# Places of the last mixture's second list given out in two parts, and new step orders on every engine

## The edit

The second list's places are given out in two parts: block 2 alone, then block 3, which first fills up the partly filled tiles of block 2 and then opens tiles of its own. `cnt`, `posn`, `tiles` and `disp` have a third step for it. GpSimd's constants for the middle attention are made in three steps of its lists instead of between them, the first mixture's scatters and first expert tiles are steps of the lists too, and a load loop of SyncE is written out. All lists have new orders.

```diff
+        PARTS = ((0, HB), (HB, HB + GB), (HB + GB, B))
...
             def scatter_rows(b):

                 h = b // HB
-                g.wait_ge(dve_front, after("posn.%d" % h))
+                g.wait_ge(dve_front, after("posn.%d" % part_of(b)))
...
+            def token_rows(b):

                 g.wait_ge(zero0_stored, 32)
-                g.wait_ge(dve_front, after("ps.0"))
-                for b in range(part * HB // 2, (part + 1) * HB // 2):
-                    scatter(b, 0)
+                g.wait_ge(dve_front, after("ps.%d" % (b // HB)))
+                scatter(b, b // HB)
...
-                    g.wait_ge(dve_front, after("qrope1.%d" % n))
+                    g.wait_ge(dve_front, after("qrope0.%d" % n, "qrope1.%d" % n))
...
                 elif kind == "posn":
                     v.wait_ge(pe_front, after("cnt.%d" % n))
...
+                    link(v.tensor_tensor(tot_e, eb(cum)[:, :, nb - 1], first, ALU.subtract))
+                    if n == 2:
+                        v.tensor_tensor(base_e, room_e, first, ALU.add)
+                        v.tensor_tensor(fill_e, fill_e, first, ALU.subtract)
+                        link(v.tensor_tensor(tot_e, tot_e, room_e, ALU.subtract))
+                        v.tensor_tensor(eb(tot), eb(off), in_e(base_e), ALU.is_lt)
...
+                    if n == 2:
+                        link(v.tensor_tensor(fill_e, fill_e, base_e, ALU.subtract))
+                        v.tensor_tensor(eb(off), eb(off), in_e(base_e), ALU.add)
+                        link(v.tensor_tensor(eb(tot), eb(tot), in_e(fill_e), ALU.mult))
+                        link(v.tensor_tensor(off, off, tot, ALU.add))
...
 FRONT "DVE", its end
-            fprod0.3 qrope0.0 fprod1.3 qrope1.0 qsplit.0 fprod2.3 fadd.2 st2.2 qrope0.1 fprod3.3 qrope1.1 qnorm.2
-            fadd.3 st2.3 v0c.1 qrope0.2 v0c.2 qrope1.2 qnorm.3 qsplit.2 qrope0.3 v0c.3 qrope1.3
+            qrope1.0 fprod1.3 qnorm.1 qrope0.0 fprod2.3 qsplit.0 fprod3.3 qrope0.1 fadd.2 st2.2 fadd.3 st2.3
+            qrope1.1 qnorm.2 qnorm.3 v0c.1 v0c.2 qrope0.2 qrope0.3 qrope1.2 v0c.3 qrope1.3 qsplit.2
...
 WOVEN "DVE", its end
-            x4.7 x5.7 x6.7 x7.7 P0.7 lg.1 E0.7 N0.6 ta.0 tb.0 N1.6 ad.2 sa.2 sb.2 N0.7 nr.2 cc.0 ps.0 te.0
-            N1.7 hd.0 gc.0 lg.2 hd.1 ad.3 sa.3 sb.3 sd.0 sd.1 nr.3 hd.2 lg.3 sd.2 ta.1 tb.1 hd.3 cc.1 ps.1
-            te.1 sd.3 wt.0
+            P0.7 E0.7 ta.0 N0.6 ad.2 sa.2 sb.2 N1.6 tb.0 N0.7 nr.2 cc.0 ps.0 N1.7 hd.0 te.0 lg.2 ad.3 sa.3 sb.3
+            hd.1 nr.3 sd.0 sd.1 hd.2 lg.3 tc.0 tc.1 tc.2 sd.2 ta.1 tb.1 hd.3 cc.1 wt.0 ps.1 sd.3 te.1
...
 WOVEN "POOL"
-            c0.0 c1.0 c0.1 c1.1 c0.2 c1.2 c0.3 c1.3 c0.4 rs.0 c1.4 c0.5 c1.5 rs.1 c0.6 c1.6 c0.7 c1.7 rs.2
-            fa.0 rs.3 fb.0
+            ow.0 c0.0 c1.0 c0.1 ow.1 c1.1 c0.2 c1.2 c0.3 c1.3 c0.4 rs.0 c1.4 c0.5 rs.1 c1.5 c0.6 c1.6 c0.7 c1.7
+            rs.2 sc.0 sc.1 sc.2 rs.3 sc.3 sc.4 sc.5 sc.6 sc.7 sc.8 sc.9 sc.10 sc.11 sc.12 sc.13 sc.14 sc.15
...
 LATE "DVE", around the last attention's end
-            N0.5 P0.7 xb.1 E0.7 affv.1 disp.0 N1.5 posn.0 tiles.0 wx.0 wx.1 N0.6 wx.2 wx.3 N1.6 N0.7 N1.7 resid.2
-            stat3.2 resid.3 stat3.3 scale.2 xb.2 wx.4 wx.5 yx.0 scale.3 xb.3 yx.1 affv.2 wx.6 yx.2 affv.3 disp.1
-            wx.7 wx.8 asum.0 posn.1 yx.3 yx.4 tiles.1 yx.5 wx.9 yx.6 wx.10 wx.11 yx.7 tallc.0 yx.8 yx.9 capc.0 wx.12
+            x5.7 x6.7 x7.7 P0.7 N0.5 xb.1 E0.7 scale.1 affv.1 disp.0 N1.5 posn.0 N0.6 N1.6 tiles.0 wx.0 wx.1
+            N0.7 wx.2 wx.3 N1.7 resid.2 stat3.2 resid.3 stat3.3 scale.2 xb.2 wx.4 wx.5 yx.0 xb.3 scale.3 affv.2
+            disp.1 affv.3 disp.2 yx.1 yx.2 wx.6 wx.7 wx.8 wx.9 asum.0 posn.1 yx.3 yx.4 wx.10 wx.11 tiles.1
+            posn.2 tiles.2 yx.5 yx.6 wx.12 wx.13 wx.14 yx.7 tallc.0 yx.8 yx.9 wx.15 wx.16 wx.17 yx.10 wx.18
...
 LATE "POOL", its second half
-            split2.3 c1.1 c0.2 c1.2 c0.3 rstd3.0 c1.3 xnrm.0 c0.4 c1.4 c0.5 c1.5 rstd3.1 xnrm.1 c0.6 c1.6 c0.7 sr.0
-            sr.1 sr.2 c1.7 sr.3 sr.4 sr.5 sr.6 sr.7 rstd3.2 xnrm.2 rstd3.3 xnrm.3 yc.0 yc.1 yc.2 sr.8 sr.9 sr.10
-            sr.11 sr.12 sr.13 sr.14 sr.15 yc.3 yc.4 yc.5 yc.6 yc.7 yc.8 yc.9 yc.10 yc.11 yc.12 yc.13 yc.14 yc.15
+            c0.7 c1.7 sr.0 sr.1 sr.2 sr.3 sr.4 sr.5 sr.6 sr.7 rstd3.2 xnrm.2 rstd3.3 xnrm.3 yc.0 yc.1 yc.2 sr.8
+            sr.9 yc.3 yc.4 sr.10 sr.11 sr.12 sr.13 sr.14 sr.15 yc.5 yc.6 yc.7 yc.8 yc.9 yc.10 yc.11 yc.12 yc.13
```

## The program it belongs to

```python
x = x + _L0_attn_ref(_layernorm(x))     # gated linear recurrence, then a gated feed-forward net
x = x + _L0_xattn_ref(_layernorm(x), ctx, ctx, mask)      # attention, 16 heads of 8, rotary
x = x + _L0_ffn_ref(_layernorm(x))      # first mixture: 8 experts, 2 per token, and a shared one
x = x + _L1_attn_ref(_layernorm(x))     # attention of the 24 queries with the largest norm
x = x + _L1_xattn_ref(ctx, ctx, _layernorm(x), mask)      # attention, 16 heads of 8
x = x + _L1_ffn_ref(x)                  # last mixture: 8 experts, 1 per token, with a capacity
```

## Baseline

| What | Value |
| --- | --- |
| Time, median of 3 runs | 668.35 us (662.79 to 671.21) |
| Profiled execution's span | 669.6 us |
| TensorE matmul busy | 574.9 us (86%) |
| VectorE busy | 430.2 us (64%) |
| ScalarE busy | 314.4 us (47%) |
| GpSimd busy | 255.8 us (38%) |
| Chain that ended last, by engine | PE 53%, DVE 18%, issue 9%, DMA 7%, POOL 5%, ACT 5% |
| TensorE busy, 0 to 40 us / 120 to 160 us | 22.24 / 32.88 us of 40 |
| TensorE busy, 240 to 280 us | 33.17 us of 40 |
| TensorE busy, 560 to 580 us, granted clock | 16.81 us of 20, 0.61 |

### One profiled run, no edit

How to read it: one execution, slowest core, us unless ns; L and a number is a source line. 1 busy time by engine, 2 the same in 40 slices (tenths; PEclk the granted TensorE clock), 3 DMA queues, 4 the chain that set the end, 5 groups by cost and what they waited for, 6 DMA issues and landing times.

```text
span 669.6 us, 15181 instructions
## 1 busy us (share of the span) xinstructions
PE 574.9 (86%) x4774; PEld 424.8 (63%) x4774; DVE 430.2 (64%) x1183; ACT 314.4 (47%) x743; POOL 255.8 (38%) x399
## 2 busy tenths in 40 slices
PE   3779998789898887898988898999999997699892
PEld 1434445356676455898977677776666674498792
DVE  4889878654677567654663766658757674357762
ACT  2676432134545523353453376564454553574451
POOL 6763524300101157560743741423122025337542
PEclk9889999887999889798999899999999996799997
DMA  9995797873341002946321101271654401103222
GB/s 281 324 183 142 197 268 188 231 164 74 78 118 36 2 32 71 368 113 185 84 60 33 43 2 38 72 186 44 171 151 111 117 4 58 37 13 95 87 63 84
DMA packets 90477, 77.22 MB, mean 115 GB/s; under 512 B 11528, under 2 KB 83616, under 8 KB 87488
## 3 DMA queue, kind: packets, MB, share of 16 engines
q1 hardware_dynamic: 85296, 67.75, 38.0%
q0 software_dynamic: 3520, 7.25, 3.5%
q10 hardware_dynamic: 1584, 1.26, 0.6%
HBM read 42.06 MB, written 33.91 MB: 113 GB/s over the span
## 4 chain that ended last, share of the span: by engine, by line
PE 53%; DVE 18%; issue 9%; DMA 7%; POOL 5%; ACT 5%; SPq 2%; DVEq 1%; POOLq 0%; ACTq 0%
PE ps L1832 6%; PE ps L2154 4%; PE ps L2046 4%; PE ps L2033 4%; PE ps L2309 3%; PE ps L2266 3%; PE ps L2291 3%; PE ps L2165 3%; DMA f<-k_scr 2%; PE ps L2262 2%; PE ps L1828 2%; ACT wa L1164 2%; PE ps L2286 2%; PE ps L2106 2%; DMA stack<-x_scr 2%
## 5 line engine op out<-in xcount | busy, mean ns | idle before, releaser
L1627 DVE TENSOR_REDUCE negm<-ps 128x4 f32<-128x512 f32 x128 | 84.4, 688 | 35.0 <-PE ps L2266 29.7
L1164 ACT ACTIVATE wa<-ps 128x1024 f32<-128x1024 f32 x64 | 65.5, 1024 | 60.7 <-PE ps L2291 50.9
L2154 PE MATMUL ps<-nT,f 128*128 128x128 f32 x368 | 50.1, 286 | 1.7 <-DVE wb L1615 0.9
L2154 PEld LDWEIGHTS ps<-nT,f 128*128 128x128 f32 x368 | 46.8, 202 | 2.5 <-DVE wb L1615 1.2
L2309 PE MATMUL ps<-wa,f 128*32 128x128 f32 x1024 | 42.4, 291 | 4.1 <-POOL f L789 2.7
L1094 ACT ACTIVATE wa<-ps,row_sums 128x128 f32<-128x128 f32 x120 | 33.8, 375 | 24.0 <-PE ps L2033 23.9
L825 POOL DMA_INDIRECT x_scr<-y_tok,selT x32 | 31.9, 998 | 25.8 <-ACT stack L1145 11.1
L2046 PE MATMUL ps<-w_w,wa 128*128 x240 | 34.1, 288 | 2.6 <-ACT wa L1094 1.6
L1904 PE MATMUL ps<-identb 128*128 128x512 bf16 x72 | 29.5, 430 | 7.6 <-issue 2.7
L2266 PEld LDWEIGHTS ps<-stack 75*128 75x128 bf16 x352 | 27.6, 98 | 11.9 <-issue 1.5
L2266 PE MATMUL ps<-stack 75*128 75x128 bf16 x352 | 34.6, 221 | 0.0
(11 more groups left out here) (396 smaller groups left out, 1491.0 us busy)
## 6 DMA issues: line engine op xcount, KB each, us to landing
k_scr<-parts SPq DMA_DIRECT2D x48, 192.0 KB, 3.0
q_scr<-parts SPq DMA_DIRECT2D x48, 192.0 KB, 2.8
stack<-k_scr SPq DMA_DIRECT2D x11, 600.0 KB, 7.3
stack<-q_scr SPq DMA_DIRECT2D x11, 600.0 KB, 5.1
w_w<-in_w SPq DMA_DIRECT2D x2, 2048.0 KB
wb<-q_scr SPq DMA_DIRECT2D x5, 600.0 KB, 5.7
f<-k_scr SPq DMA_DIRECT2D x5, 600.0 KB, 8.1
x_scr<-sel SPq DMA_DIRECT2D x2, 1472.0 KB, 10.3
```

What stands on the lines that cost most here:

```text
L1164: link.release(act.activation(wa[:, u % 2, :], BF[u % 2], ACT.Exp, scale=SCALE), hWA.filled, hWA.at(stage, n * 4 + u), hB.freed)
L1627: v.tensor_reduce(negm[:, g4 * 4:g4 * 4 + 4, j], A[u % 2].rearrange("p (h k) -> p h k", h=4), AX.X, ALU.max, negate=True).then_inc(hA.free ...
L2154: last = mm(A[x % 2][:, c * S:(c + 1) * S], gu_of[x % NGU][:, c * S:(c + 1) * S], nT[:, k % 2, q * S:(q + 1) * S], start=True, stop=True)
```

## A guess before measuring

The prediction took TensorE's unchanged work, busy 86% of the span, as most of the time, with only hand-overs able to move. Its terms, 4.4 + 1 + 4 - 1 = 8.4 us gained, led to 660 us, range 647 to 671.

## Measured

The kernel now needs 9.5% more time.

The kernel became slower: 729.49 us (median of 4 runs, 725.22 to 731.79) against 666.21 us for the kernel before timed beside it, a ratio of 1.0946 with the interval 1.0881 to 1.1010. The forecast was 660 us with a range of 647 to 671.

The account below looks back on a forecast made before the run.

Parts of the forecast that it names:

- TensorE's work constant: Whole kernel: TensorE, busy 86% of the span, keeps the same work; only hand-overs where the chain leaves it can move.
- three hand-overs: Start of the first attention, first expert gather and end of the first list's places: 4.4, 1 and 4 us gained.
- Splits of the last two query blocks side by side: Start of the first attention: rotating block 3 before VectorE's split of block 2 lets both splits overlap, 4.4 us gained.
- First expert gather: Before the first expert tile: ten scatters stay ahead, but VectorE is ready sooner as copies move back, 1 us gained.
- The two normalisations behind the first list's places: End of the first list's places: both directly behind them, 2.7 us for the first, up to 5 the second, 4 counted.
- Added operations of the second part: Last mixture, called bound by TensorE: some fifteen more small VectorE operations, 1 us lost, no gain from earlier scatters.
- The rival that the prediction named: Added place arithmetic delays weight products for TensorE's last tiles and new orders open waits: 674 us; no separate chance given.

## Looking back

### Why the prediction was wrong

**Main cause.** The new step orders made the kernel slower, not the work that the change adds. With the orders of before put back and all the rest of the change kept, the kernel took 674.4 us instead of 729.5: 55.1 of the 63 us. Of them 28 us go with the lists ahead of the first attention (the changed kernel with only those put back took 701.4 us in one run) and 25 us with the lists of the two mixtures and the later attentions. With the new orders and the places in one part it took 723.1 us, still 8.8% slower than before. With the orders of before and the places in one part it took 663.8 us, so the rest of the rewriting costs nothing.

**How an order alone costs that much.** Each engine takes its steps in a fixed sequence and TensorE's outputs go to few banks. The new lists put steps of one kind one behind the other on VectorE: four weight copies, then 17 small operations of the places, then the output of tile 3. TensorE's product for tile 5 needs the bank of that output, and its own new list has only one hidden product and tile 4's output product to do between the two; it waited 5.55 us. In the kernel before VectorE took as long from the output of tile 2 to that of tile 3 (8.61 us, now 8.63), but TensorE's list had work to fill it and waited 0.75 us. Seven such waits in the last mixture make 18.4 us, where the kernel before had one of 0.8. Putting the tile steps of the first mixture back in alternation, spreading VectorE's steps of tiles 3 to 6 in the last and changing nothing else gave 711.5 us, 18.0 us back; in its profile the first mixture's tiles took 87.8 us instead of 95.2 and the last mixture's 91.8 instead of 99.0. So this cause is shown for 15 to 18 us of the 55. For the lists ahead of the first attention only the whole is shown, 28 us; that it is the same mechanism there (a recurrence product waiting 5.14 us for a bank whose reader stands behind a key split on VectorE) is read from the trace and was not tried by itself. Executions with the same lists differed by up to 9.7 us at the first expert tile (292.3 to 301.9 us), so single profiles don't fix these terms to the microsecond.

With the waits came a lower clock. After each of TensorE's three waits of over 5 us behind the first load (5.14, 5.25 and 5.55 us) the granted clock was 0.50, the lower of its two levels (1.2 GHz), at 57 to 67, 292.2 to 302 and 642.4 to 650 us. Between 40 and 80 us it was 1.00 in the kernel before, with 38.08 us busy, and 0.87 in the changed one, with 30.27 us busy; over the last mixture it was 0.94 and 0.89. There nearly the same matmuls (546 and 552) took 72.14 and 77.02 us of busy time, so about 5 of the 18 us lost in that stage are matmuls that ran longer.

**The step that failed.** The prediction held TensorE's work constant (its matmuls stayed, 4774 and 4778, though they ran 14.4 us longer), and then took three hand-overs as all that the new orders change, at 8.4 us gained in all. But every list of every engine was new; a hand-over that cost little in the old order cost 5 us in another, and none of those was counted. In place of the 8.4 us gained, the orders lost 55.1 us. Where the largest loss came, the 28 us that go with the lists ahead of the first attention, the prediction looked only at the last of VectorE's steps, the split of query block 2 and the rotation of block 3.

**Term by term.**

- *Splits of the last two query blocks side by side, 4.4 us gained.* They do run side by side, VectorE's from 145.43 and GpSimd's from 145.69. But everything ahead of them came later, TensorE's first score product by 20.7 us. Beside GpSimd's, VectorE's split took 5.56 us (145.43 to 150.99) instead of 3.62 (117.76 to 121.38), and VectorE's first score reductions, which stand behind it, started only at 151.25, so that TensorE waited 3.61 us. And there was little to gain: the first attention of the kernel before began at 124.01, without those queries, and TensorE's wait for their load, at 146.17, was 1.36 us. By that row the chain could give about 1.4 us, not 4.4.
- *First expert gather, 1 us gained.* The GpSimd step that the ten scatters stand behind came at 272.44 instead of 250.26, and from it to the first expert tile it took 26.4 us instead of 18.2. The scatters were not what came last: the shared expert's product on VectorE (292.21), behind weight copies and top-2 steps, was. In the kernel before it was so too: its first expert tile, at 268.45, came behind that product (262.51), and the load at 264.20 that the prediction took for the gate ended a wait of only 1.95 us, at 272.47. The copies that moved back, counted as a help, now stand ahead of the top-2 steps, and TensorE's wait for these grew from 1.79 to 5.25 us.
- *The two normalisations behind the first list's places, 4 us gained.* From the places' end (554.11 before, 591.42 after) the first normalisation came after 2.73 us instead of 4.13, so 1.4 us were gained, the second after 7.77 instead of 7.47, none. VectorE was free for it, but TensorE's list puts the sums that it needs later, behind scores and values of the next part; VectorE's row says what it waited for:

```profile
599.19 0.26 DVE L1685 RECIPROCAL rec<-ps 128x16 f32<-128x16 f32 x1 [4.46 <-PE ps L2361]
```

  Also, the prediction put the end of the places at 555.54, which is the end of the tile counts behind them.
- *Added operations of the second part, 1 us lost.* They cost 10.6 us in the old orders (674.4 against 663.8 us with one part). VectorE's busy time in the last mixture grew by 5.95 us with them and the stage by 10.1, as they stand ahead of outputs that TensorE waits for: its waits for outputs there grew from 0.6 to 5.2 us. The prediction called the stage bound by TensorE; it was busy 72.14 of 81.5 us there, but each tile also needs VectorE in time.

The rival that the prediction named, added arithmetic that delays the last tiles and orders that open new waits, was right in kind. Its 674 us is by chance what the kernel took with the two-part places and without the new orders; with them it was 55 us short.

### What to carry to other kernels

Where a change gives engines new static orders, count every list as changed, not the hand-overs that look better in the diff: for each bank or buffer, look for what now stands on the reader's engine between the producer's end and the read. With two banks, four copies and a chain of 17 operations of 0.2 us ahead of a read stopped TensorE for 5.55 us, where 8.61 us on VectorE had cost 0.75 with other TensorE work beside them. So try the steps of a tile loop in alternation, and a long chain of small operations where TensorE's own list has work to cover it. Time a new order apart from the feature that it came with: here the feature cost 10.6 us in the old order, and the new order 55.1.

### What the hardware showed that was not expected

VectorE's split of a block into three bf16 parts ran at two speeds in the same execution. Ahead of the first attention GpSimd was idle (its first row after 8.94 us of idleness is at 55.26); at 145.69 it ran its own split beside VectorE's. VectorE's rows of after:

```profile
51.69 0.43 DVE L442 CAST parts<-f 128x512 bf16<-128x512 f32 x1 [0.26 <-DVE f L438]
52.27 0.69 DVE L443 TENSOR_TENSOR f<-f,parts 128x512 f32<-128x512 f32 x1
...
146.37 1.16 DVE L442 CAST parts<-f 128x512 bf16<-128x512 f32 x1 [0.26 <-DVE f L436]
147.67 0.99 DVE L443 TENSOR_TENSOR f<-f,parts 128x512 f32<-128x512 f32 x1
```

The cast went from 0.43 to 1.16 us and the subtraction from 0.69 to 0.99. GpSimd's own subtraction (L443) took 1.38 us there, and 1.15 us in the kernel before (L434), where VectorE was not splitting. Side by side the two splits took 6.6 us (145.43 to 152.01); one after the other, at the speeds of the kernel before, they take 3.62 and 5.58 us, 9.2 in all. Running them together saved 2.6 us and not the 3.6 of the shorter one.

The Trainium skill, page "SBUF — State Buffer", section "Who interferes with whom", says that VectorE and GpSimd share one pair of ports, that copies and casts in VectorE's fast modes take it, and that a VectorE operation with two inputs in SBUF contends with GpSimd's reads. The rows agree in that VectorE's casts and two-input subtractions and GpSimd's two-input operations became longer; GpSimd's casts took 0.61 us in both kernels. Of VectorE's two-port modes the page also says that whoever issues first holds the pair for the whole instruction and the other is blocked; the trace shows longer durations on both engines, and no run here separates waiting from slower running.
